# Layer 0 of a two-layer attention and expert kernel: a token list from one-hot products, and an expert stage written out with gathers

## The chip, the core and the metric

The kernel runs on one core of a Trainium2 chip. The metric is the device time of one execution in microseconds (us). Five engines work beside each other, each on its own list of instructions and in order: PE (TensorE, matrix products and transposes), DVE (VectorE), ACT (ScalarE), POOL (GpSimd, which also issues the indirect DMAs) and SP (SyncE, which issues the plain DMAs). They wait for each other through semaphores.

## What is computed

Two layers, each an attention block and a block of experts, on 8 sequences of 512 tokens with 256 features. The part that the change touches is the routing of layer 0 and its experts:

```python
logits = x @ gate_weight.T                      # 4096 tokens, 32 experts
probs = softmax(logits); topw, topi = top_k(probs, 8)
topw = topw / topw.sum(-1)
pos = running count of the tokens of that expert, minus 1
buf[e, pos] = x          # up to 256 tokens of each expert; later ones are dropped
gate, up = split(buf[e] @ gate_up[e].T)          # 192 columns each
eo = (silu(gate) * up) @ down[e].T
out[token] = sum over its 8 experts of topw * eo[e, pos]
x = x + tanh(g_ffn[0]) * out
```

Layer 1 has the same shape with 8 experts, the best 2 per token, 1024 rows per expert. The attention ahead of it (16 heads of width 16, causal in layer 0) feeds the routing through a layer norm.

## The kernel before

The program has five stages, one behind the other: `constants`, `attention` for layer 0, `experts0`, `attention` for layer 1, `experts1`. Between two stages all engines meet.

`attention` is software-pipelined over the 8 sequences (items). Its loop runs over `it`, from -3 on; in one turn of it the engines work on five items at once: scores, exponentials and values of item `it` (`cur`), the row maxima of item `it+1` (`nxt`), context and keys of `it+2` (`nn`), norm and queries of `it+3` (`n3`), and output projection, second norm and routing of `it-1` (`prev`). A turn has 64 steps `u`. In each step PE does one block of scores (`L629`, `L632`) and one block of maxima (`L616`, `L619`), and at the steps that the table `TRIPS` names one further job into one of two work banks: (kind, which item relative to `it`, part, half, bank). The order on each engine is fixed by the code, so whatever waits on an engine holds up all that stands behind it. PE may be two blocks of maxima ahead of DVE, which reduces them (`L763`).

On POOL a turn consists of `low` and `rest` (differences of 128x1024 blocks, `L980`, `L976`), `norm1` and `norm2` (the reciprocal roots of the two norms, `L963` to `L969` and `L985`, `L987`), and `scatter` (`L993`): for item `it-2` (`done`) 32 indirect DMAs in layer 0, each of which writes 128 token rows of 289 numbers (256 features, the token's number, 32 weights) to the slots of one of their 8 experts in the DRAM table `rows`. The list `cut` spreads the 32 over the turn: 4, 4, 8 ahead of `norm2`, then 16. DVE computes the slots in `route`, 16 links at steps 45 to 60. Slots that no token takes have to hold a harmless row, so SP fills the whole table `rows` and some spare rows of other tables at the end of turn -1 (`L515`, `L517`), and POOL waits for that before its first scatter.

`experts0` runs over 32 experts in a hardware loop of two experts per round (`pipeline`, L93). For each expert SP loads five pieces of weights and the expert's 256 rows from `rows` (`L1063` to `L1066`), PE transposes rows and weights (`turn`, `L1087` to `L1098`), multiplies (`up`, `L1109`; `down_`, `L1119`), and POOL adds the results to the residual in DRAM by two indirect DMAs with addition (`L1207`). Two adds may touch the same token, so `add` waits until those of the expert before have landed. PE's order is up of an expert, transposes of the next, down of the expert. DVE's is `hidden` (the product with the silu, `L1174`, `L1175`), `evac` of the next expert's transposes (`L1158`, `L1160`), `result` (`L1182`), and `gates` (token numbers and weights out of the rows, `L1168`, `L1169`), which waits for earlier adds, and SP's next load waits for `gates` (`w_done`).

## Time and profile before

| what | us |
|---|---|
| median of 3 runs (lowest, highest) | 2245.77 (2242.34, 2251.04) |
| the profiled execution, by its own time | 2248.58 |
| its span, first to last instruction | 2246.9 |
| last slot numbers of layer 0 (`L899`) | at 674.26 |
| last scatter of layer 0 (`L993`) | at 721.48 |
| first weight load of `experts0` (`L1063`) | at 730.27 |
| first load of `attention`, layer 1 (`L311`) | at 1032.75 |

Times in the rows are counted from the first instruction of the span. PE is busy for 83% of the span, DVE for 48%, ACT for 36%, POOL for 34%. The granted clock is given in parts of TensorE's upper level, 2.4 GHz; 0.50 is the lower level, 1.2 GHz. A share of busy time averages over stages with different limits, so the stages are read one by one.

### The profile page before, as it was taken

Reading aid. Unit: us, or ns where it says so; the run is one execution under the profiler, and the core shown is the slowest. Engines: PE = TensorE matmul, PEld = TensorE weight load, DVE = VectorE, ACT = ScalarE, POOL = GpSimd, SP = SyncE. Lnnn points to the kernel's source line nnn. Section 1 sums busy time; section 2 is a strip of 40 time slices with the busy share of each in tenths; the row PEclk is TensorE's granted clock in tenths of the full one; section 3 lists DMA queues with packets and bytes.
Section 4 is the critical chain, followed back from the end, with each engine's and each line's share of the span. In section 5 each row is a group of like instructions: output and inputs, shape, how many; then the busy total and the mean of one; then the engine's idle time right before and its main releaser. Section 6 shows DMA issues by size and latency. Waiting matters only on the chain. (4 is left out here: it accounts for less than half of the span.)

```text
span 2246.9 us, 30633 instructions
## 1 busy us (share of the span) xinstructions
PE 1855.2 (83%) x10235; PEld 1039.1 (46%) x10235; DVE 1076.5 (48%) x2838; ACT 807.7 (36%) x1652; POOL 761.1 (34%) x669
## 2 busy tenths in 40 slices
PE   2669999998960888883689999999992899999995
PEld 1335555555430656552233444444331466666664
DVE  3556766666630333334487788787731121221211
ACT  1235655554530222210246666666670111111110
POOL 1211257656676233331320133122113233333322
PEclk9889999999965898986899999999996899999998
DMA  3483455323100677763333343233112333333323
GB/s 92 158 247 116 134 182 177 107 74 80 32 20 1 188 190 182 191 180 74 114 111 96 103 136 97 79 122 107 54 42 89 90 75 76 76 73 71 71 31 94
DMA packets 219527, 237.52 MB, mean 106 GB/s; under 512 B 42513, under 2 KB 210240, under 8 KB 218503
## 3 DMA queue, kind: packets, MB, share of 16 engines
q1 hardware_dynamic: 182538, 192.19, 28.0%
q0 software_dynamic: 36864, 43.75, 9.8%
q8 instruction: 68, 1.11, 0.2%
q14 instruction: 57, 0.47, 0.1%
HBM read 164.96 MB, written 130.05 MB: 131 GB/s over the span
## 5 line engine op out<-in xcount | busy, mean ns | idle before, releaser
L763 DVE TENSOR_REDUCE nmx<-mxb 128x1 f32<-128x512 f32 (+3 forms) x1024 | 586.7, 585 | 263.9 <-PE mxb L619 151.0
L671 ACT ACTIVATE pt<-stb 128x512 f32<-128x512 f32 (+3 forms) x1024 | 497.9, 519 | 370.1 <-PE stb L632 203.3
L616 PE MATMUL mxb<-kst,qst 96*128 96x512 bf16 (+4 forms) x1024 | 355.4, 350 | 61.7 <-DVE nmx L763 52.4
L993 POOL DMA_INDIRECT rows<-rowb,idx x320 | 315.8, 987 | 186.9 <-DVE idx L899 94.3
L629 PE MATMUL stb<-qst,kst 99*128 99x512 bf16 (+4 forms) x1024 | 348.3, 347 | 19.2 <-DMA qst<-m3T 17.1
L643 PE MATMUL ob<-pt,va 128*32 128x512 f32 (+3 forms) x2048 | 233.7, 528 | 1.6 <-ACT pt L671 1.1
L1297 PE MATMUL e_h_bank<-e_xT,e_w 128*128 128x512 f32 x512 | 226.0, 600 | 6.1 <-ACT e_xT L1337 5.4
L1311 PE MATMUL e_y_bank<-e_w,e_h 128*128 128x256 f32 x1024 | 226.9, 379 | 0.0
L629 PEld LDWEIGHTS stb<-qst,kst 102*128 102x128 bf16 (+1 forms) x1024 | 100.0, 99 | 257.7 <-ACT pt L671 159.2
L1311 PEld LDWEIGHTS e_y_bank<-e_w,e_h 128*128 128x128 f32 x1024 | 192.9, 190 | 31.8 <-issue 7.2
L976 POOL TENSOR_TENSOR qk<-qk,parts 128x1024 f32<-128x1024 f32 x32 | 68.1, 2128 | 397.4 <-ACT qk L704 214.3
L1451 POOL DMA_INDIRECT x_after_l<-e_y,e_token x64 | 99.5, 1555 | 282.5 <-DVE e_y L1416 267.8
L616 PEld LDWEIGHTS mxb<-kst,qst 99*128 99x128 bf16 (+1 forms) x1024 | 101.3, 99 | 184.9 <-DVE nmx L763 125.4
L1207 POOL DMA_INDIRECT x_after_l<-e_y,e_token x64 | 99.2, 1550 | 205.6 <-issue 96.4
L1297 PEld LDWEIGHTS e_h_bank<-e_xT,e_w 128*128 128x128 f32 x512 | 97.7, 192 | 125.6 <-issue 125.0
L1346 ACT ACTIVATE e_h<-e_h_bank,e_b_e 128x512 f32<-128x512 f32 x64 | 44.0, 687 | 270.6 <-PE e_h_bank L1297 270.6
L1401 DVE TENSOR_SCALAR e_h<-e_h_bank,e_b_e 128x512 f32<-128x512 f32 x64 | 48.1, 751 | 171.4 <-PE e_h_bank L1297 171.4
L1412 DVE TENSOR_TENSOR e_y<-e_y_bank,e_b 128x512 f32<-128x512 f32 x32 | 22.1, 692 | 201.8 <-PE e_y_bank L1311 201.8
L619 PE MATMUL mxb<-hide_max,identb 128*128 128x128 bf16 x512 | 114.7, 225 | 0.0
L632 PE MATMUL stb<-hide_st,identb 128*128 128x128 bf16 x512 | 112.6, 222 | 0.0
L980 POOL TENSOR_TENSOR parts<-qk,parts 128x1024 bf16<-128x1024 f32 x32 | 68.0, 2126 | 108.7 <-DVE parts L758 108.7
L1109 PE MATMUL e_bank<-e_xT,e_guT 128*128 128x256 f32 x384 | 102.1, 421 | 0.8 <-ACT e_dnT L1139 0.8
(195 smaller groups left out, 2263.9 us busy)
## 6 DMA issues: line engine op xcount, KB each, us to landing
qk_parts<-parts SPq DMA_DIRECT2D x16, 1536.0 KB, 6.4
qst<-qk_parts SPq DMA_DIRECT2D x384, 64.0 KB, 2.2
kst<-qk_parts SPq DMA_DIRECT2D x384, 64.0 KB, 2.2
rows<-rows SPq DMA_DIRECT2D x16, 1060.0 KB, 7.0
e_w<-in_L_ffn_w SPq DMA_DIRECT2D x16, 1024.0 KB, 7.5
e_row<-rows SPq DMA_DIRECT2D x32, 289.0 KB, 4.8
crow<-in_ctx SPq DMA_DIRECT2D x16, 512.0 KB, 4.0
x_after_l<-xres SPq DMA_DIRECT2D x16, 512.0 KB, 3.3
```

The source lines that it names most:

```text
L616: last = pe.matmul(out[:, 0:nk], qst[par][0:rows_used, h, qt * P:(qt + 1) * P], kst[par][0:rows_used, h, 0:nk], start=True, stop=not causal)
L619: last = pe.matmul(out[:, nk - P:nk], c.identb[:, :], c.hide_max[:, :], start=False, stop=True)
L629: last = pe.matmul(out[:, q0:S], kst[par][0:ROWS, h, kt * P:(kt + 1) * P], qst[par][0:ROWS, h, q0:S], start=True, stop=not causal)
L632: last = pe.matmul(out[:, q0:q0 + P], c.identb[:, :], c.hide_st[:, :], start=False, stop=True)
L643: last = pe.matmul(ob[32 * j:32 * j + 32, q0:S], va[b % 3][:, kt, 4 * g + j, :], pt[:, 4 * (kt % 2) + j, q0:S], start=kt == 0, stop=kt == ...
L671: act.activation(pt[:, u % 8, q_from(kt):S], stb[(STEPS * b + u) % N_ST][:, q_from(kt):S], ACT.Exp, scale=SCALE).then_inc(s["st_free"], 1)
L763: dve.tensor_reduce(nmx[:, qt, h:h + 1], mxb[(STEPS * n + u) % N_MX][:, 0:k_to(qt)], AX.X, ALU.max, negate=True).then_inc(s["max_free"], 1)
L993: pool.indirect_dma_start(rows, bass.IndirectOffsetOnAxis(idx[b % 2][:, i, k:k + 1], 0), rowb[b % 2][:, i, :], None, bounds_check=LAST_ROW ...
L1109: last = pe.matmul(out, guT[par][:, ci, q, :], xT[par][:, ci, :], start=ci == 0, stop=ci == NC - 1)
L1297: last = pe.matmul(hb[q % 4][:, :], w1_s[par][:, ci, k * P:(k + 1) * P], xT[par][:, ci, blk * HALF:(blk + 1) * HALF], start=ci == 0, stop= ...
L1311: last = pe.matmul(yb[t][:, i * D:(i + 1) * D], h[blk][:, k, (2 * t + i) * P:(2 * t + i + 1) * P], w2_s[par][:, k, :], start=k == 0, stop= ...
L1451: pool.indirect_dma_start(x, bass.IndirectOffsetOnAxis(token[par][:, i:i + 1], 0), y[par][:, i, :], None, bounds_check=T + SPARE - 1, oob_ ...
```

## The change

Layer 0's tokens are no longer scattered to slots. Each item's normed rows and weights, 512 rows of 288 numbers, are stored in token order by one plain DMA into a DRAM table `table` (`store_rows`, on SP at the end of the turn of `prev`). The list of which token sits in which slot is built on the chip: for each of the four 128-token tiles of an item and each of the 8 choices, a one-hot row over the lower 7 bits of the slot number (`lo1`, 128x128) and a row over the upper bits holding the token's number plus one (`hv`, 128x64) are made by `one_hot`, 16 instructions for a tile; PE multiplies them in a new trip `list` (8 products of 64 columns into a work bank), and DVE adds the result to the list (`enlist`, three small instructions). The trips stand at steps 7, 24, 30 and 49 of the turn of `done`. `one_hot` runs on POOL in the places of the scatters; for two tiles of the last item it runs on DVE. A further turn is added for the last item's lists. `route` gets two more links. The fills of the slot table go; of the spare rows smaller pieces are written, one at the end of each of turns 0 to 3.

`experts0` is written out for 32 experts with constants in place of registers. POOL gathers the rows of an expert from `table` by two indirect DMAs, two experts ahead; token numbers come from the list and weights from the row itself, so `gates` is gone. There are three buffers of `row`, `y` and `dnT`, two of `h`. SP's load waits for the transposes of the expert before last. DVE does `evac` of the next expert first, then `hidden`, then `result`.

```diff
-        ITERATIONS = range(-3, B + 1)
+        ITERATIONS = range(-3, B + 2)
...
+            def store_rows(b):
+                sp.wait_ge(s["row_rdy"], b + 1)
+                sp.wait_ge(s["gate_rdy"], b + 1)
+                sp.dma_start(rows[rows_of(b), :].rearrange("(t p) w -> p t w", p=P), rowb[0][:, :, :]).then_inc(s["row_out"], 16)
...
-                if layer == 0 and it == -1:
-                    for at_ in range(SPARE, SLOTS, SPARE):
-                        sp.dma_start(rows[at_:at_ + SPARE, :], rows[0:SPARE, :]).then_inc(c.empty0, 16)
-                    for x in c.spares:
-                        sp.dma_start(x, rows[0:SPARE, 0:x.shape[1]]).then_inc(c.empty0, 16)
+                if layer == 0 and prev is not None:
+                    store_rows(prev)
+                if layer == 0 and 0 <= it < len(c.spares):
+                    dst = c.spares[it]
+                    sp.dma_start(dst, c.blank[0:dst.shape[0], 0:dst.shape[1]]).then_inc(c.empty0, 16)
...
+                elif kind == "list":
+                    dve_made = b == B - 1 and t % 2
+                    pe.wait_ge(s["oh_dve" if dve_made else "oh_pool"], made(b, t))
+                    for k in range(8):
+                        done = pe.matmul(out[:, 0:N_HI], lo1[t % 2][:, k, :], hv[t % 2][:, k, :], start=k == 0, stop=k == 7)
...
+                elif link == 15:
+                    last = dve.tensor_scalar(idx[0][:, :, :], k8[:, :, :], -1.0, NOWHERE, ALU.mult, ALU.add)
+                elif link == 16:
+                    dve.tensor_scalar(lo_u[:, :, :], idx[0][:, :, :], P - 1, None, ALU.bitwise_and)
...
+                    last = dve.tensor_scalar(hi_u[:, :, :], idx[0][:, :, :], 7, None, ALU.logical_shift_right)
+                else:
+                    wait(dve, s["oh_pool"], 4 * b)
+                    dve.tensor_copy(lo_f[:, :, :], lo_u[:, :, :])
+                    dve.tensor_copy(hi_f[:, :, :], hi_u[:, :, :]).then_inc(s["idx_rdy"], 1)
+                    dve.sem_inc(s["rchain"], 1)
...
+            def enlist(b, t):
+                got = bank_of("list", t)[:, 0:N_HI]
+                at = 4 * b + t
+                dve.wait_ge(full["list"], at + 1)
+                wait(dve, s["lchain"], at)
+                dve.tensor_scalar(part_[:, :], got, 0.0, float(P * at), ALU.is_gt, ALU.mult)
+                dve.tensor_tensor(listed[:, :], got, listed[:, :], ALU.add).then_inc(evac["list"], 1)
+                dve.wait_ge(evac["list"], at + 1)
+                dve.tensor_tensor(listed[:, :], listed[:, :], part_[:, :], ALU.add).then_inc(s["lchain"], 1)
...
-                    if 56 <= u < 61 and prev is not None:
+                    if 56 <= u < 45 + N_LINK and prev is not None:
                         route(prev, u - 45)
...
+            def one_hot(b, t):
+                pool.wait_ge(s["idx_rdy"], b + 1)
+                wait(pool, full["list"], 4 * b + t - 1)
+                for k in range(8):
+                    pool.tensor_scalar(lo1[t % 2][:, k, :], c.lanes[:, :], lo_f[:, t, k:k + 1], None, ALU.is_equal)
+                for k in range(8):
+                    last = pool.tensor_scalar(hv[t % 2][:, k, :], c.lanes[:, 0:N_HI], hi_f[:, t, k:k + 1], c.tok1[:, 0:1],
+                                              ALU.is_equal, ALU.mult)
+                last.then_inc(s["oh_pool"], 1)
...
+            def place(b, quarter):
+                if layer:
+                    scatter(b, NSCAT // 4 * quarter, NSCAT // 4 * (quarter + 1))
+                elif b < B - 1 or quarter % 2 == 0:
+                    one_hot(b, quarter)
+
...
                 if nn is not None:
                     low(nn, 0)
                 if done is not None:
-                    scatter(done, cut[0], cut[1])
+                    place(done, 0)
                 if n3 is not None:
                     norm1(n3)
                 if nn is not None:
                     rest(nn, 1)
                 if done is not None:
-                    scatter(done, cut[1], cut[2])
+                    place(done, 1)
                 if nn is not None:
                     low(nn, 1)
-                if done is not None and prev is not None:
-                    scatter(done, cut[2], cut[3])
                 if prev is not None:
                     norm2(prev)
                 if done is not None:
-                    scatter(done, cut[3] if prev is not None else cut[2], cut[4])
+                    place(done, 2)
+                    place(done, 3)
                 if n3 is not None:
                     rest(n3, 0)
...
-                wait_apart(sp, s["w_done"], at(1, n, -1), s["passed"])
...
+            for e in range(E0):
+                wait(sp, s["dn_full"], e - 1)
...
-                sp.dma_start(row[par][:, :, :], rows[bass.ds(e * CAP0, CAP0), :].rearrange("(t p) w -> p t w", p=P)).then_inc(rows_in[par], 16)
...
+                    sp.dma_start(gu_nat[par][p0:p0 + n_p, q, :], gate_up[e, f:f + n_p, :]).then_inc(weights_in[par], 16)
+                sp.dma_start(dn_nat[par][:, :, :], down[e].rearrange("(c p) f -> p c f", p=P)).then_inc(weights_in[par], 16)
+                if e % 2:
+                    for at_ in itertools.islice(fills, 1):
+                        sp.dma_start(rows_next[at_:at_ + SPARE, :], rows_next[0:SPARE, :]).then_inc(s["emptied"], 16)
...
-                up(cur)
-                if nxt:
-                    turn(nxt)
-                down_(cur)
-
-            pipeline(pe, E0, turn, iteration)
+            turn(0)
+            for e in range(E0):
+                up(e)
+                if e + 1 < E0:
+                    turn(e + 1)
+                down_(e)
...
-            def gates(n):
-
-                par = n[1]
-                e = n[0] * 2 + n[1]
-                dve.wait_ge(rows_in[par], n[0] * 16 + 16)
-                wait(dve, s["added"], at(16 * TILES, n, -16 * TILES))
-                dve.tensor_copy(token[par][:, :], row[par][:, :, D])
-                dve.tensor_copy(wcol[par][:, :].unsqueeze(2), row[par][:, :, bass.ds(e + (D + 1), 1)]).then_inc(s["w_done"], 1)
...
+                dve.wait_ge(s["silu_done"], e + 1)
+                dve.wait_ge(s["up_full"], 2 * e + 2)
+                wait(dve, s["y_full"], e - 1)
...
+                dve.wait_ge(s["y_full"], e + 1)
+                wait(dve, added[(e - 3) % 2], 16 * TILES * ((e - 3) // 2 + 1))
...
+                    last = dve.tensor_scalar(y[e % 3][:, i, :], y_b[:, i * D:(i + 1) * D], row[e % 3][:, i, D + e:D + e + 1],
...
-            def iteration(cur, nxt):
-                hidden(cur)
-                if nxt:
-                    evac(nxt)
-                result(cur)
-                if nxt:
-                    gates(nxt)
...
+            evac(0)
+            for e in range(E0):
+                if e + 1 < E0:
+                    evac(e + 1)
+                hidden(e)
+                result(e)
...
+            def gather(e):
+                wait(pool, s["y_done"], e - 2)
+                wait(pool, s["x_full"], e - 2)
...
+                    pool.indirect_dma_start(row[e % 3][:, i, :], None, table,
+                                            bass.IndirectOffsetOnAxis(token[:, TILES * e + i:TILES * e + i + 1], 0),
+                                            bounds_check=T + CAP0 - 1, oob_is_err=True).then_inc(rows_in[e % 3], 16)
+
+            def add(e):
+                if e > 0:
+                    pool.wait_ge(added[(e - 1) % 2], 16 * TILES * ((e - 1) // 2 + 1))
+                pool.wait_ge(s["y_done"], e + 1)
...
+                for i in range(TILES):
+                    pool.indirect_dma_start(x, bass.IndirectOffsetOnAxis(token[:, TILES * e + i:TILES * e + i + 1], 0), y[e % 3][:, i, :], None,
+                                            bounds_check=T + SPARE - 1, oob_is_err=True, compute_op=ALU.add).then_inc(added[e % 2], 16)
...
+            gather(0)
+            gather(1)
+            for e in range(E0):
+                if e + 2 < E0:
+                    gather(e + 2)
+                add(e)
```

Where the instructions stand. On POOL, one full turn of layer 0 with an item `done`; before, from the first `low` to the last scatter:

```order
L980 TENSOR_TENSOR parts<-qk,parts 128x1024
L993 DMA rows<-rowb_0,idx_0 8192x289 x4
L963 TENSOR_SCALAR rstd<-mv 128x4
L965 TENSOR_TENSOR rstd<-rstd,mhalf 128x4
L976 TENSOR_TENSOR qk<-qk,parts 128x1024
L993 DMA rows<-rowb_0,idx_0 8192x289 x4
L980 TENSOR_TENSOR parts<-qk,parts 128x1024
L993 DMA rows<-rowb_0,idx_0 8192x289 x8
L985 TENSOR_SCALAR rstdb<-mvb 128x4
L987 TENSOR_TENSOR rstdb<-rstdb,mhalf 128x4
L993 DMA rows<-rowb_0,idx_0 8192x289 x16
```

After, the same turn (lo and hv are `lo1` and `hv`):

```order
L1068 TENSOR_TENSOR parts<-qk,parts 128x1024
L1088 TENSOR_SCALAR lo_0_0<-lanes,lo_f 128x128 x8
L1090 TENSOR_SCALAR hv_0<-lanes,hi_f,tok 128x64 x8
L1051 TENSOR_SCALAR rstd<-mv 128x4
L1053 TENSOR_TENSOR rstd<-rstd,mhalf 128x4
L1064 TENSOR_TENSOR qk<-qk,parts 128x1024
L1088 TENSOR_SCALAR lo_1_0<-lanes,lo_f 128x128 x8
L1090 TENSOR_SCALAR hv_0<-lanes,hi_f,tok 128x64 x8
L1068 TENSOR_TENSOR parts<-qk,parts 128x1024
L1073 TENSOR_SCALAR rstdb<-mvb 128x4
L1075 TENSOR_TENSOR rstdb<-rstdb,mhalf 128x4
L1088 TENSOR_SCALAR lo_0_0<-lanes,lo_f 128x128 x8
L1090 TENSOR_SCALAR hv_0<-lanes,hi_f,tok 128x64 x8
```

The 32 indirect DMAs of a turn give way to four pairs of eight instructions; the pair of the third tile (step 30) stands right behind `norm2`.

On PE, steps 6 to 8 of the first turn with an item `done`; before:

```order
L643 MATMUL ob<-pt,va_0 32x512 x4
L629 MATMUL stb_0<-qst_0,kst_0 128x384
L632 MATMUL stb_0<-hide_st,identb 128x128
L616 MATMUL mxb_0<-kst_0,qst_0 128x512
L619 MATMUL mxb_0<-hide_max,identb 128x128
L629 MATMUL stb_0<-qst_0,kst_0 128x256
L632 MATMUL stb_0<-hide_st,identb 128x128
L616 MATMUL mxb_0<-kst_0,qst_0 128x128
L619 MATMUL mxb_0<-hide_max,identb 128x128
L565 MATMUL work_0<-ident,oT_0 128x128 x4
L629 MATMUL stb_0<-qst_0,kst_0 128x256
```

After:

```order
L682 MATMUL ob<-pt,va_0 32x512 x4
L668 MATMUL stb_0<-qst_0,kst_0 128x384
L671 MATMUL stb_0<-hide_st,identb 128x128
L655 MATMUL mxb_0<-kst_0,qst_0 128x512
L658 MATMUL mxb_0<-hide_max,identb 128x128
L638 MATMUL work_0<-hv_0,lo_0_0 128x64 x8
L668 MATMUL stb_0<-qst_0,kst_0 128x256
L671 MATMUL stb_0<-hide_st,identb 128x128
L655 MATMUL mxb_0<-kst_0,qst_0 128x128
L658 MATMUL mxb_0<-hide_max,identb 128x128
L599 MATMUL work_0<-ident,oT_0 128x128 x4
```

The list product stands between the score and maximum blocks of step 7 and those of step 8, ahead of the transposes of step 8.

On DVE in the expert stage, one expert in the loop before (ISA and REGISTER_ALU are waits and counters):

```order
L1174 TENSOR_TENSOR e_h<-e_bank,e_silu 128x256
L1175 TENSOR_TENSOR e_h<-e_bank,e_silu 64x256
L1157 ISA
L1158 COPY e_xT<-e_bank 128x512
L1159 REGISTER_ALU
L1160 COPY e_guT<-e_bank 128x384
L1182 TENSOR_SCALAR e_y<-e_bank,e_wcol,gates 128x256 x2
L1166 ISA
L82 ISA
L1168 CAST e_token<-e_row 128x2
L1169 ISA
L1169 COPY e_wcol<-e_row 128x2
```

After:

```order
L1248 COPY e_xT<-e_bank 128x512
L1250 COPY e_guT<-e_bank 128x384
L1256 TENSOR_TENSOR e_h<-e_bank,e_silu 128x256
L1257 TENSOR_TENSOR e_h<-e_bank,e_silu 64x256
L1263 TENSOR_SCALAR e_y<-e_bank,e_row,gates 128x256 x2
L1248 COPY e_xT<-e_bank 128x512
```

The copies of the next expert's transposes have moved ahead of the two products that make `e_h`, and the two instructions of `gates` are gone.

## Rows read from the trace of the kernel before

**Rows 1.** Windows, one steady turn, `experts0`: length, busy PE, PEld, DVE, ACT, POOL, clock, DMA.

```profile
335.00:405.00 70.00, 65.24 (x536) 37.91 (x535) 48.54 (x149) 38.67 (x90) 42.72 (x40) 0.98 0.49 152
...
745.00:1027.00 282.00, 232.41 (x1059) 161.84 (x1057) 97.89 (x252) 58.96 (x155) 98.95 (x64) 0.93 0.70 179
```

**Rows 2.** Timeline between layer 0's attention and experts: start, length, engine, line.

```profile
674.26 0.18 DVE L899 TENSOR_SCALAR idx<-k 128x32 uint32<-128x32 f32 x1
...
721.48 0.97 POOL L993 DMA_INDIRECT rows<-rowb,idx  x1 [0.31 <-issue]
...
730.27 2.07 SPq L1063 DMA_DIRECT2D e_gu_nat<-in_L_ffn_gate_up_proj  x4
```

**Rows 3.** SP's timeline in turn 0; then the table of waits, 140 to 200.

```profile
156.18 6.80 SPq L471 DMA_DIRECT2D qst<-qk_parts  x6
...
PE stb L629 <- DMA qst<-m3T: 17.1, 1, 17.1
```

**Rows 4.** Waits of DVE in turns with scatters: total, times, longest; timeline of PE.

```profile
DVE rowb L818 <- POOL rstdb L987: 25.6, 6, 4.9
...
371.16 0.34 PE L616 MATMUL mxb<-kst,qst 99*128 99x384 bf16 x1 [4.18 <-DVE nmx L763]
```

**Rows 5.** Timeline of one steady turn, around steps 7 and 30.

```profile
337.51 2.12 POOL L980 TENSOR_TENSOR parts<-qk,parts 128x1024 bf16<-128x1024 f32 x1 [2.90 <-DVE parts L758]
...
340.97 0.27 PE L629 MATMUL stb<-qst,kst 102*128 102x256 bf16 x1
...
363.30 0.37 DVE L811 BATCH_NORM_AGGREGATE mvb<-st6b 128x2 f32<-128x6 f32 x4
...
364.38 0.23 PE L629 MATMUL stb<-qst,kst 102*128 102x128 bf16 x1
```

**Rows 6.** POOL's small instructions: two from the timeline, three groups (count, busy, mean ns).

```profile
3.42 0.28 POOL L186 TENSOR_SCALAR_AFFINE_SELECT hide_st<-hide_st 128x128 bf16<-128x128 bf16 x1
3.67 0.28 POOL L188 TENSOR_SCALAR_AFFINE_SELECT hide_max<-hide_max 128x128 bf16<-128x128 bf16 x1
...
L980 POOL TENSOR_TENSOR parts<-qk,parts 128x1024 bf16<-128x1024 f32 x32 | 68.0, 2126 | 108.7 <-DVE parts L758 108.7
...
L987 POOL TENSOR_TENSOR rstdb<-rstdb,mhalf 128x4 f32<-128x4 f32 x16 | 16.7, 1041 | 1.3
...
L985 POOL TENSOR_SCALAR rstdb<-mvb 128x4 f32<-128x4 f32 x16 | 3.8, 238 | 86.8 <-DVE mvb L811 86.7
```

**Rows 7.** Timeline of PE, the rank products.

```profile
671.40 0.35 PE L598 MATMUL work<-sel,onesb 128*128 128x32 bf16 x7
```

**Rows 8.** Windows behind a stall of PE in another steady turn.

```profile
300.00:302.00 2.00, 0.67 (x6) 0.26 (x10) 1.30 (x6) 0.00 (x0) 1.80 (x2) 0.50 0.75 224
...
304.00:306.00 2.00, 2.00 (x8) 1.23 (x6) 0.81 (x2) 0.74 (x2) 1.66 (x2) 0.50 1.05 356
```

**Rows 9.** Timeline of POOL's adds in `experts0`, and the next stage's first load.

```profile
877.51 1.55 POOL L1207 DMA_INDIRECT x_after_l<-e_y,e_token  x1 [6.98 <-DMA x_after_l<-e_y,e_token]
...
885.89 1.55 POOL L1207 DMA_INDIRECT x_after_l<-e_y,e_token  x1 [4.98 <-issue]
...
1023.87 1.55 POOL L1207 DMA_INDIRECT x_after_l<-e_y,e_token  x1 [3.06 <-DMA x_after_l<-e_y,e_token]
...
1032.75 0.38 SPq L311 DMA_DIRECT2D pt<-in_L_xattn_Wq  x1
```

**Rows 10.** Timeline of one expert: PE's rows transposes and down product, DVE's products and copy.

```profile
867.86 0.60 PE L1087 MATMUL e_bank<-ident,e_row 128*128 128x128 f32 x4
...
868.45 0.41 DVE L1175 TENSOR_TENSOR e_h<-e_bank,e_silu 64x256 f32<-64x256 f32 x1
...
869.37 0.54 DVE L1160 COPY e_guT<-e_bank 128x384 f32<-128x384 f32 x1
...
869.39 2.48 PE L1119 MATMUL e_bank<-e_dnT,e_h 128*128 128x256 f32 x8
...
874.65 0.65 PE L1087 MATMUL e_bank<-ident,e_row 128*128 128x128 f32 x4
```

More of the change, by code:

```diff
@@ L223, in attention @@
     NOWHERE = NOWHERE0 if layer == 0 else NOWHERE1
[L224 removed]
+    N_LINK = 18 if layer == 0 else 16
     ROW_MASK = STACK
@@ L262, in attention @@
         rstd, rstdb = t_("rstd", [P, NT]), t_("rstdb", [P, NT])
-        rowb = [t_(f"rowb{i}", [P, NT, W]) for i in range(2)]
+        N_ROW = 2 if layer else 1
+        rowb = [t_(f"rowb{i}", [P, NT, W]) for i in range(N_ROW)]
         lgs, ex, rep = t_("lgs", [P, NT, E]), t_("ex", [P, NT, E]), t_("rep", [P, NT, E])
@@ L660, in _ @@
                         kind, k, t, part, _ = TRIPS[u]
-                        if item(it, k) is not None:
+                        if item(it, k) is not None and (kind != "list" or layer == 0):
                             trip(kind, item(it, k), t, part)
@@ L908, in _ @@
                         maxima(nxt, u)
+                    if layer == 0 and done is not None:
+                        if u in (7, 30) and done == B - 1:
+                            one_hot(done, (7, 30).index(u) * 2 + 1)
+                        if u in (8, 24, 30, 49):
+                            enlist(done, (8, 24, 30, 49).index(u))
                     if u < 3 and cur is not None:
```

274 lines of the change are left out of this document (147 added, 127 removed), and 1 row of the table TRIPS.

## The prediction

> **What bounds the kernel now.** I read the windows by stage first, then the timeline between stages, then the waits inside a turn and inside an expert. In a steady turn of layer 0's attention PE is busy 65.24 of 70.00 us at a granted clock of 0.98 [rows 1]: PE sets the pace there, and what makes it wait is paid in full. Between layer 0's attention and its experts almost only POOL works: the slot numbers of the last item are there at 674.26, the last scatter starts at 721.48, and the first weights are loaded at 730.27 [rows 2]. That is 56 us in which PE, DVE and ACT stand. In the expert stage PE is busy 232 of 282 us [rows 1], and the adds set the pace: one expert's first add starts at 877.51, the next one's at 885.89, after 4.98 us of idle time in which the add before landed [rows 9]. 282 us over 32 experts is 8.8 us each; 8.38 is the undisturbed period, and some are longer (6.98 of idle time in the row at 877.51).
>
> **The change, part by part.**
>
> *Fills.* SP's first stack load of turn 0 starts at 156.18, behind the issue of the fills, and PE then waits 17.1 us for a small transfer that stands behind them on SP [rows 3]. After the change a quarter or less of those bytes is written, in four turns. I take -17 us. Bounds: -19 (PE also loses clock there) and -12 (part of the wait turns up again behind the last piece).
>
> *norm2 no longer behind scatters.* In a turn DVE waits for POOL's `rstdb`, 25.6 us in six times, and PE with it, 4.18 us in the turn shown [rows 4]. The cause is the eight scatters ahead of `norm2`. In four turns (2 to 5) this reaches PE in full: 4 x 4.2 = -17 us.
>
> *The list trips on PE.* PE now waits for POOL's one-hot rows. Call X the time that POOL needs for one tile's 16 instructions. The trace has none like them. The nearest are the two selects over 128x128, 0.28 us each and starting 0.25 apart [rows 6]. Lower bound: the 4-column `tensor_scalar`, 0.238, less some overlap: 0.19 each, X = 3.0. Upper: the two-operand difference, 2.126 us for 1024 columns, 2.08 ns a column; 128 columns and 64 columns on top of 0.23 give 0.50 and 0.36, so X = 8 x 0.50 + 8 x 0.36 = 6.9. I take 0.27 each, near the select (the wider half has its width, the other is narrower but has two operations): X = 4.3.
> Step 7: POOL ends `low` at 337.51 + 2.12 = 339.63 and starts the first tile then; PE reaches the place, ahead of step 8's scores, at 340.97 [rows 5]. PE waits X - 1.3 = 3.0 us, in the four turns (2 to 5) that have a `low`.
> Step 30: DVE's means end at 363.30 + 0.37 = 363.67; `norm2` takes 0.24 + 1.04 [rows 6] and some signalling, so POOL starts the third tile at about 365.1; PE is at the place at 364.38 [rows 5]. PE waits X + 0.8 = 5.1 us, in six turns (2 to 7).
> Steps 24 and 49 have several us to spare. Waits: 4 x 3.0 + 6 x 5.1 = +42.6 us.
> Behind such a stop the granted clock is 0.50 for up to 6 us [rows 8], so half of that is lost; the stop of 4.18 cost some 2 to 3 us so. At step 30 of turns 2 to 5 a stop of that size was there already; new are four at step 7 and two at step 30: 6 x 2 = +12 us (bounds 0 and 18).
> The products: seven rank products with 32 columns take 0.35 us [rows 7], 0.05 each; 8 x 0.05 x 24 trips beside busy PE = +10 us. DVE's three enlisting instructions and two more links are small ones on an engine that is 70% busy; they hide behind PE. So does the row store: SP's queue is at step 53 then and has nothing due before step 6 of the next turn.
>
> *The tail.* After 674.26: the last item's route ends about 2 us later (its third-tile enlistment now stands on DVE ahead of `norm2_apply`), two links 0.9, POOL's first tile 4.3, its list 0.5, POOL's next tile 4.3 (its buffer comes free with the first list), list 0.5, two enlistments and the final pair 2.5, and for the meeting of the engines 6 of the 8.8 us from 721.48 to 730.27, since no scatter has to land: 21 us against 56, -35 us.
>
> *The expert stage.* Each add still waits until the one before has landed, so 3.4 us of issue and about 5 of landing stay: POOL's gathers fit into the landing. What goes is the wait of `gates` for older adds, so the 10 us periods should. PE's cycle gets longer: transposes start at 867.86, the down product at 869.39, the next transposes at 874.65 [rows 10], 6.8 us in all. Now `e_h` comes behind the copies: the second copy starts at 869.37 and takes 0.54; the products add 0.75 and the signal 0.2, so the down product can start at 870.9 instead of 869.4: a cycle of 8.3, as long as the adds' period. Two chains of equal length disturb each other; I take 8.5 us, 32 x (8.8 - 8.5) = -10. Bounds: -16 (8.3), and +16 where each wait of PE also costs about 1 us at the lower clock (9.3). Before, the next stage began at 1032.75, 8.9 us after the last pair of adds began, at 1023.87 [rows 9]; the semaphores cleared at the end add some 3: together -7 us.
>
> *Sum.* -17 - 17 + 42.6 + 12 + 10 - 35 - 7 = about -11.5 us against the profiled 2248.58: 2237. That execution is 2.8 us above the median of the runs, 2245.77, so I forecast **2234 us**, 0.5% faster.
>
> **Rivals.**
> 1. *POOL's small instructions are dear (slower).* Each tenth of a us in the mean of one is 1.6 us in X; PE's ten waits and the two tiles of the tail make 12 us of each us of X. The sum crosses zero at X = 5.3 (0.33 each) and 0.5% slower at X = 6.2 (0.39). At the upper bound, 6.9, it is -11.5 + 12 x 2.6 = +20: 2266. For it: each instruction reads a number per partition as operand, the second half two of them, which no POOL row shows. Against it: the selects. The Trainium skill (GPSIMD Engine Reference, 7. Performance pitfalls for Q7 kernels) puts many small reads at about 102 cycles each that do not overlap; by that page, at its 1.2 GHz, an estimate of 24 such reads is 2 us a tile and the result 2258, a rule against the change that no row here can test.
> 2. *PE is the bound of the expert stage.* If PE's waits for `e_h` lower the clock, the stage takes 9.3 us an expert: 23 us worse than forecast, 2257. For it: rows 8; against: 1.5 us is shorter than the stops seen there.
> 3. *The waits stay small.* If POOL overlaps its instructions (X = 3.0), the sum is -11.5 - 16 = -27, and with the adds at 8.3 -33: 2212. For it: the selects start closer than they last.
> 4. *The new turn does not shorten the tail*, because its lists run one behind the other with every hand-over at 2 us rather than 0.5: eight hand-overs, +12: 2246. Against it: in the expert stage the down product starts 0.5 us after the products that it waits for end (868.45 + 0.41 to 869.39, rows 10).
>
> **How the numbers follow.** Forecast and its near neighbours 0.42, rival 1 0.20, rival 2 0.10, rival 3 0.20, rival 4 0.08. X from 3.0 to 6.9 alone spans -16 to +31 around 2234; with the expert stage's -6 and +26 and half of each combined, 8 times in 10 between 2200 and 2268; the likeliest case's own range is 2222 to 2246. Within 0.5% (11 us) this kernel's time cannot be told from no change: 2234.5 to 2257. The forecast stands at that edge. Faster: rival 3 and 0.24 of the forecast's case, 0.44; same: the other 0.18 of it, rival 4 and half of rival 2, 0.31; slower: rival 1 and the other half of 2, 0.25.
>
> **What would show it.** Right: PE waits of about 3 us ahead of the list product at step 7 and 5 at step 30, once a turn, and the clock low behind them; turns 2 to 5 some 7 to 9 us longer than 70; first expert load some 15 to 20 us behind the last slot numbers; no 17 us wait near 157; adds 8.3 to 8.6 apart. Wrong: one-hot instructions over 0.33 us or under 0.2; a wait at step 24 or 49; POOL idle for DVE's result in the expert stage, which would put the bound on PE.

## Result: slower by 5%, and the profile after

The changed kernel takes 2367.15 us (median of 10 runs, 2354.11 to 2375.64) against 2247.81 us before: ratio 1.0522, 95% interval 1.0492 to 1.0551. The forecast was 2234 us, its range ended at 2268. The profiled execution of the changed kernel took 2371.37 us, span 2369.9. Three moments show where its 123 us of span more are:

| | before | after | difference |
|---|---|---|---|
| first weight load of `experts0`, that is constants and attention | 730.27 | 805.59 | +75.3 |
| from there to the first load of layer 1's attention | 302.5 | 344.7 | +42.2 |
| from there to the end of the span | 1214.2 | 1219.6 | +5.5 |

The last stretch is unchanged code; over the runs below it spans 1215 to 1223 us, so the 5.5 us are left out of the argument.

**Attention.** The windows of the changed kernel (length, then busy time of PE, PEld, DVE, ACT, POOL, with instructions; granted clock, DMA share, GB/s) answer to [rows 1]:

```profile
140.00:200.00 60.00, 59.36 (x483) 33.47 (x482) 41.04 (x102) 36.26 (x84) 9.75 (x6) 1.00 0.34 104
335.00:405.00 70.00, 49.98 (x406) 30.36 (x405) 35.99 (x109) 25.16 (x61) 44.41 (x71) 0.85 0.27 82
806.00:1150.00 344.00, 259.67 (x1088) 181.70 (x1088) 92.09 (x192) 62.07 (x161) 170.71 (x128) 0.85 0.62 155
```

The first line shows the gain that was forecast: where PE had waited 17.1 us for a transfer behind the fills [rows 3], it is now busy without a gap. The second shows the loss: in 70 us of the steady turns PE works 50 us (65 before) at a clock of 0.85 (0.98). What PE waits for stands in the page's groups (count, busy time, mean ns; idle time ahead of them):

```profile
L1088 POOL TENSOR_SCALAR lo<-lanes,lo_f 128x128 bf16<-128x128 bf16 x240 | 141.9, 609 | 64.2 <-DVE hi_f L955 63.3
...
L1090 POOL TENSOR_SCALAR hv<-lanes,hi_f,tok 128x64 bf16<-128x64 bf16 x240 | 136.5, 590 | 0.0
L638 PE MATMUL work<-hv,lo 128*128 128x64 bf16 x256 | 16.3, 220 | 149.2 <-POOL hv L1090 147.2
```

A one-hot instruction on POOL takes 0.61 or 0.59 us, not 0.27, and PE idles 147 us ahead of the list products. Rows picked from the timelines of PE (its list products with a wait) and of POOL:

```profile
433.31 0.59 PE L638 MATMUL work<-hv,lo 128*128 128x64 bf16 x8 [7.71 <-POOL hv L1090]
...
456.49 0.55 PE L638 MATMUL work<-hv,lo 128*128 128x64 bf16 x8 [1.94 <-POOL hv L1090]
...
473.19 0.58 PE L638 MATMUL work<-hv,lo 128*128 128x64 bf16 x8 [9.90 <-POOL hv L1090]
...
523.21 0.59 PE L638 MATMUL work<-hv,lo 128*128 128x64 bf16 x8 [7.71 <-POOL hv L1090]
```

```profile
444.36 2.13 POOL L1064 TENSOR_TENSOR qk<-qk,parts 128x1024 f32<-128x1024 f32 x1
446.47 4.91 POOL L1088 TENSOR_SCALAR lo<-lanes,lo_f 128x128 bf16<-128x128 bf16 x8
451.38 4.97 POOL L1090 TENSOR_SCALAR hv<-lanes,hi_f,tok 128x64 bf16<-128x64 bf16 x8
...
462.92 1.04 POOL L1075 TENSOR_TENSOR rstdb<-rstdb,mhalf 128x4 f32<-128x4 f32 x1
463.95 4.66 POOL L1088 TENSOR_SCALAR lo<-lanes,lo_f 128x128 bf16<-128x128 bf16 x8
468.59 4.45 POOL L1090 TENSOR_SCALAR hv<-lanes,hi_f,tok 128x64 bf16<-128x64 bf16 x8
```

The waits stand at steps 7, 24 and 30, and the fourth row is step 7 of the next turn. The third tile's rows start the moment `norm2` is done (463.95) and end at 473.04, where PE goes on. From step 7 of one turn to step 7 of the next pass 523.21 - 433.31 = 89.9 us instead of 70.

Over the whole of it, by SP's stores of the residual in turns 1 and 8 (at 239.26 and 653.52 before, at 214.86 and 752.17 after): the changed kernel is 24.4 us ahead at the first of them, takes 123.0 us longer between the two, and 23.3 us less from the second to the first weight load. That makes the +75.3.

**Between the stages**, in answer to [rows 2], the timeline of the tail:

```profile
781.02 0.18 DVE L948 TENSOR_SCALAR idx<-k 128x32 uint32<-128x32 f32 x1
...
781.84 1.54 DVE L964 TENSOR_SCALAR lo<-lanes,lo_f 128x128 bf16<-128x128 bf16 x8
781.90 4.87 POOL L1088 TENSOR_SCALAR lo<-lanes,lo_f 128x128 bf16<-128x128 bf16 x8 [7.11 <-DVE hi_f L955]
783.30 1.94 DVE L966 TENSOR_SCALAR hv<-lanes,hi_f,tok 128x64 bf16<-128x64 bf16 x8
...
801.52 0.58 PE L638 MATMUL work<-hv,lo 128*128 128x64 bf16 x8 [9.15 <-POOL hv L1090]
...
805.59 2.07 SPq L1164 DMA_DIRECT2D e_gu_nat<-in_L_ffn_gate_up_proj  x4
```

From the last slot numbers to the first weights pass 24.6 us (56 before). DVE, which makes two of these tiles, needs 3.4 us for one; POOL needs 9.3.

**The expert stage**, in answer to [rows 9, 10]: rows of two experts, picked from the timelines of POOL, PE, DVE and SP.

```profile
946.95 0.50 SPq L1168 DMA_DIRECT2D rows<-rows  x1
947.05 1.06 POOL L1280 DMA_INDIRECT e_row<-table,token  x1 [0.30 <-issue]
...
949.62 1.62 POOL L1289 DMA_INDIRECT x_after_l<-e_y,token  x1 [1.51 <-DVE e_y L1263]
951.55 1.58 POOL L1289 DMA_INDIRECT x_after_l<-e_y,token  x1 [0.31 <-issue]
953.43 1.09 POOL L1280 DMA_INDIRECT e_row<-table,token  x1 [0.30 <-issue]
954.83 1.06 POOL L1280 DMA_INDIRECT e_row<-table,token  x1 [0.30 <-issue]
954.87 1.10 PE L1179 MATMUL e_bank<-ident,e_row 128*128 128x128 f32 x4 [4.37 <-DMA e_row<-table,token]
...
961.18 0.99 DVE L1263 TENSOR_SCALAR e_y<-e_bank,e_row,gates 128x256 f32<-128x256 f32 x2 [2.67 <-PE e_bank L1213]
963.04 1.62 POOL L1289 DMA_INDIRECT x_after_l<-e_y,token  x1 [7.16 <-DVE e_y L1263]
...
970.81 1.62 POOL L1289 DMA_INDIRECT x_after_l<-e_y,token  x1 [1.51 <-DVE e_y L1263]
```

The adds hardly wait for the landing of the add before any more (9.7 us in four times in the whole stage; 81.2 in 14 before). POOL waits for DVE's results, 91 us in 21 times between 850 and 1110, and PE for gathered rows, 36.5 us in 11 times. The starts of the adds lie 13.4 us apart and then 7.8 (949.62, 963.04, 970.81); over the stage most are 7.8 to 9.7 apart, ten are 11.4 to 16.3, and the mean is 10.1 (8.8 before). The gather issued at 947.05 goes out beside a fill of 1 MB (`L1168`, 946.95), and PE gets its rows only at 954.87; the slowest gathers of the stage land after 9.1 us.

### The profile page after: what moved, and what is told of

Same layout as the page of the kernel before. It is cut to its first block and busy times, and to the rows that moved or that the text cites. A ratio compares the mean times of both kernels' runs of the same rounds, so it can differ in the third digit from the quotient of the medians.

```text
span 2369.9 us, 30483 instructions
## 1 busy us (share of the span) xinstructions
PE 1904.8 (80%) x10491; PEld 1073.9 (45%) x10491; DVE 1098.7 (46%) x2932; ACT 808.6 (34%) x1652; POOL 858.7 (36%) x960
## 5 line engine op out<-in xcount | busy, mean ns | idle before, releaser
L1536 POOL DMA_INDIRECT x_after_l<-e_y,e_token x64 | 99.4, 1554 | 281.9 <-DVE e_y L1501 267.2
L1088 POOL TENSOR_SCALAR lo<-lanes,lo_f 128x128 bf16<-128x128 bf16 x240 | 141.9, 609 | 64.2 <-DVE hi_f L955 63.3
L1289 POOL DMA_INDIRECT x_after_l<-e_y,token x64 | 102.1, 1596 | 147.0 <-DVE e_y L1263 117.7
L1090 POOL TENSOR_SCALAR hv<-lanes,hi_f,tok 128x64 bf16<-128x64 bf16 x240 | 136.5, 590 | 0.0
L638 PE MATMUL work<-hv,lo 128*128 128x64 bf16 x256 | 16.3, 220 | 149.2 <-POOL hv L1090 147.2
```

What stands on the lines that cost most here:

```text
L1088: pool.tensor_scalar(lo1[t % 2][:, k, :], c.lanes[:, :], lo_f[:, t, k:k + 1], None, ALU.is_equal)
L1090: last = pool.tensor_scalar(hv[t % 2][:, k, :], c.lanes[:, 0:N_HI], hi_f[:, t, k:k + 1], c.tok1[:, 0:1], ALU.is_equal, ALU.mult)
L1289: pool.indirect_dma_start(x, bass.IndirectOffsetOnAxis(token[:, TILES * e + i:TILES * e + i + 1], 0), y[e % 3][:, i, :], None, bounds_chec ...
```

## The experiments

All are edits of the changed kernel. The table gives what the profile of each showed: the first weight load of `experts0`, the length of that stage, and the time with the ratio to the kernel before (to its runs of the same session, with medians of 2246.8 to 2250.0 us).

| run | first load | stage | median, us | ratio, interval |
|---|---|---|---|---|
| before | 730.3 | 302.5 | 2247.8 | |
| after | 805.6 | 344.7 | 2367.2 | 1.0522, 1.0492 to 1.0551 |
| 1 later list products | 678.5 | 335.5 | 2234.2 | 0.9941, 0.9915 to 0.9968 |
| 2 rows on DVE | 686.7 | 326.1 | 2241.1 | 0.9964, 0.9934 to 0.9993 |
| 3 gather further ahead | 810.1 | 277.7 | 2306.8 | 1.0252, 1.0196 to 1.0308 |
| 4 hidden products first | 809.9 | 329.0 | 2356.6 | 1.0472, 1.0416 to 1.0528 |
| 5 constants | 785.4 | | 2346.0, one run | |
| 6 gather ahead, hidden first | 809.6 | 290.2 | 2308.4 | 1.0250, 1.0208 to 1.0291 |
| 7 as 2 and 6 | 684.9 | 278.4 | 2187.8 | 0.9734, 0.9697 to 0.9770 |
| 8 as 1 and 6, last item on DVE | 674.7 | 279.8 | 2174.4 | 0.9672, 0.9641 to 0.9702 |
| 9 fills in the attention | 807.6 | 284.1 | 2315.2 | 1.0291, 1.0252 to 1.0330 |
| 10 as 8, fills in the attention | 674.8 | 241.6 | 2139.4 | 0.9507, 0.9481 to 0.9534 |
| 11 as 10, copies first | 673.0 | 271.4 | 2166.1 | 0.9632, 0.9597 to 0.9667 |
| 12 constants, 64 columns | 830.6 | | 2379.8, one run | |

Runs 1 and 2 leave the expert stage as the change has it, and it took 335.5 and 326.1 us there, against 344.7: a difference of under some 20 us in that one column decides nothing by itself.

**1. Later list products.**

```diff
-    0: ("c", 2, 0, 0, 0), 1: ("c", 2, 1, 0, 1), 7: ("list", -2, 0, 0, 0), 24: ("list", -2, 1, 0, 1),
-    30: ("list", -2, 2, 0, 0), 49: ("list", -2, 3, 0, 0), 3: ("k", 2, 0, 0, 0), 4: ("k", 2, 0, 1, 0), 5: ("shift", 0, 1, 0, 1),
+    0: ("c", 2, 0, 0, 0), 1: ("c", 2, 1, 0, 1), 18: ("list", -2, 0, 0, 0), 24: ("list", -2, 1, 0, 1),
+    48: ("list", -2, 2, 0, 0), 59: ("list", -2, 3, 0, 0), 3: ("k", 2, 0, 0, 0), 4: ("k", 2, 0, 1, 0), 5: ("shift", 0, 1, 0, 1),
...
-                        if u in (8, 24, 30, 49):
-                            enlist(done, (8, 24, 30, 49).index(u))
+                        if u in (19, 25, 49, 60):
+                            enlist(done, (19, 25, 49, 60).index(u))
```

> Three of the four list products of a turn stand later on TensorE: at steps 18, 48 and 59 rather than 7, 30 and 49 (the second stays at 24), and the instructions of VectorE that take them go with them. GpSimd's work and its order stay. My theory: the time went into TensorE's waits for GpSimd's one-hot rows, 9.2 us a tile, and the half clock behind each wait. Then the 16 waits of turns 2 to 7 go but for a few us, the first expert load comes at 675 to 700 us rather than 805.6, and the kernel takes 2240 to 2265 us against 2367. The rival: the 37 us a turn that GpSimd now works delay whatever stands behind them on it (the low and rest parts of the next items' keys, the norms), so the waits only change their name: first expert load past 770, over 2330 us.

Measured: first load at 678.5, 127 us earlier, and 2234.2 us. The first load is where my theory had it (675 to 700), the kernel a little faster than it had (2240 to 2265). The window of a steady turn, and the waits of PE from 195 to 690 (total, times, longest):

```profile
335.00:405.00 70.00, 66.77 (x577) 38.80 (x575) 53.23 (x163) 39.01 (x90) 51.25 (x78) 1.00 0.41 124
```

```profile
PE work L638 <- POOL hv L1090: 39.3, 10, 10.9
```

POOL works more in this window (51.25 us) than in the changed kernel's, the instructions are as long (0.61, 0.58), and PE is at full clock. The waits fell by 108 us (147.2 to 39.3), and 19 us more came back with them. That is the clock: between the stores of turns 1 and 8, in which PE has 3342 instructions in either kernel, it is busy 381.85 us at a clock of 0.98 in run 1 and 409.67 us at 0.87 in the changed kernel. That stretch is 128.2 us shorter in run 1: 104.8 us less of these waits (112.7 to 7.9) and 27.8 us less work, of which other waits took back 4. The rival, that POOL's load would hold up what stands behind it, falls. The price of POOL's rows is paid only where PE reaches the product before they are there.

**2. All one-hot rows on DVE.**

```diff
+MADE_AT = {**{u: (0, (2 * u, 2 * u + 1)) for u in range(4)}, **{10 + i: (1, (i,)) for i in range(8)},
+           **{18 + i: (2, (i,)) for i in range(8)}, **{34 + i: (3, (i,)) for i in range(8)}}
...
+                        if u in MADE_AT:
+                            one_hot(done, *MADE_AT[u])
```

> All one-hot rows of layer 0 are made by VectorE, one or two pairs of instructions a step (3.4 us a tile, by the tiles that it makes in the last turn), none by GpSimd; the list products stay at steps 7, 24, 30 and 49. My theory (the price of the rows on GpSimd is what makes the waits): the waits at steps 7 and 30 go, VectorE's 47 busy us in 70 become 61, and the tail gets some 8 us shorter; first expert load at 670 to 700 us against 805.6, kernel 2235 to 2265 us. The rival that the list products and their short instructions are what costs, wherever the rows are made: first expert load past 770, over 2330 us. The rival that VectorE becomes the bound of a turn: turns of 76 us or more, first expert load near 720 to 740, 2285 to 2305 us.

Measured: 686.7 and 2241.1 us, with the products at their old steps. So it is POOL's price and not the trips as such. The DVE rival falls too: the first load is 33 us or more ahead of its 720 to 740. DVE's instructions are 0.29 and 0.32 us long in this kernel, half of POOL's.

**5 and 12. What the price consists of.** In run 5 the instructions compare with constants instead of a number per partition; in run 12 each 128-column comparison is besides split into two of 64 columns, the second with a multiplication by 1. Both kernels leave the lists empty, and every slot points to a spare row; so only the attention is read in them.

```diff
-                    pool.tensor_scalar(lo1[t % 2][:, k, :], c.lanes[:, :], lo_f[:, t, k:k + 1], None, ALU.is_equal)
+                    pool.tensor_scalar(lo1[t % 2][:, k, :], c.lanes[:, :], float(k), None, ALU.is_equal)
...
-                    last = pool.tensor_scalar(hv[t % 2][:, k, :], c.lanes[:, 0:N_HI], hi_f[:, t, k:k + 1], c.tok1[:, 0:1],
+                    last = pool.tensor_scalar(hv[t % 2][:, k, :], c.lanes[:, 0:N_HI], float(k), 0.0,
```

> GpSimd's sixteen instructions of a tile compare with constants written into the instruction instead of a number per partition, and the second half multiplies by the constant 0, so its lists stay empty and the slots that it should fill point to spare rows; shapes, types, counts, order and waits are those of the changed kernel. My theory: the operand per partition is what makes them 0.58 to 0.61 us, against 0.28 for the select over as many columns: with constants 0.25 to 0.32 us each, 4 to 5 us a tile, TensorE's waits for the rows 40 to 60 us instead of 147, first expert load at 715 to 745 us. The rival that the comparison on this shape and type costs it: 0.55 to 0.61 us each as now, the waits near 147 us, first expert load at 800 to 810.

> As the version with constants in GpSimd's instructions (its lists stay empty, the slots point to spare rows), and each of the eight 128-column comparisons in two of 64 columns, the second with a multiplication by 1. It measures the price by columns and by operation, which the constants left at 0.535 us for 128 columns with one operation and 0.441 for 64 with two. If the time goes by columns, 64 columns with one operation take 0.28 to 0.34 us and the second operation costs 0.10 or more; if it is a fixed price for each instruction, 0.42 to 0.50 us and the second operation next to nothing.

Measured, the groups of POOL in run 5 and then in run 12:

```profile
L1088 POOL TENSOR_SCALAR lo<-lanes 128x128 bf16<-128x128 bf16 x240 | 125.6, 535 | 78.2 <-DVE hi_f L955 68.3 <-PE work L638 0.9
L1090 POOL TENSOR_SCALAR hv<-lanes 128x64 bf16<-128x64 bf16 x240 | 102.3, 441 | 9.4
```

```profile
L1089 POOL TENSOR_SCALAR lo<-lanes 128x64 bf16<-128x64 bf16 x240 | 104.7, 436 | 8.2
...
L1088 POOL TENSOR_SCALAR lo<-lanes 128x64 bf16<-128x64 bf16 x240 | 91.7, 382 | 70.8 <-DVE hi_f L955 61.6 <-PE work L638 0.9
```

My theory, that the operands make up most of it, falls: without them 0.535 and 0.441 us remain of 0.609 and 0.590. Its rival, that they cost nothing, does not hold whole either: first load at 785.4, waits of 126.5 us. An operand per partition costs 0.074 us (0.609 - 0.535, and half of 0.590 - 0.441). Neither reading of run 12 fits alone: 64 columns with one operation take 0.382 us, so a column costs (0.535 - 0.382) / 64 = 2.4 ns, a second operation 0.05 (0.436 - 0.382), and some 0.23 is left that does not go by columns, if the two widths lie on a line. Run 5 also tests the forecast's slope: a tile is 8 x 0.074 + 8 x 0.149 = 1.8 us shorter, and the first load comes 20 us sooner, 11 us for each us of X (the forecast had 12).

**3, 4 and 6. The loop of the expert stage.** Run 3 gives the rows a fourth buffer and issues the gather one expert sooner; run 4 puts the hidden products ahead of the copies on DVE; run 6 does both.

```diff
-            for e in range(E0):
-                if e + 2 < E0:
-                    gather(e + 2)
+            gather(2)
+            for e in range(E0):
+                if e + 3 < E0:
+                    gather(e + 3)
                 add(e)
```

```diff
+                hidden(e)
                 if e + 1 < E0:
                     evac(e + 1)
-                hidden(e)
                 result(e)
```

> In layer 0's expert stage a fourth row buffer, and the gather of expert e+3 (not e+2) ahead of the add of expert e on GpSimd. My theory: the stage is bound by a loop through GpSimd's queue, in which an expert's result waits for the next expert's rows (TensorE turns those first), and their gather is issued only behind the add of two experts before: about 21 us for two experts. One expert further ahead the loop spans three experts, 7 to 8 us each, and the adds' own chain of issue and landing is the bound again: stage from the first weight load to the next stage's first load about 300 us against 344.7, adds 8.3 to 8.8 us apart and even, kernel 2320 to 2330 us against 2367. The rival that TensorE with its lower clock and the later hidden products is the bound: 335 to 345 us, kernel about 2365. The rival that gathers and adds slow each other's landing down: 330 or more, with the adds' landing as the wait.

> In layer 0's expert stage VectorE makes the hidden products of an expert ahead of the two copies of the next expert's transposes, as the kernel before has it; all else as in the changed kernel. My theory: TensorE's 21 us of waits for the hidden products stand beside the loop through GpSimd's queue, so little of them comes back: stage 335 to 345 us against 344.7, kernel 2357 to 2367 us. The rival that TensorE's own cycle (with the later hidden products and the clock that falls behind each wait) bounds the stage: 21 us and some clock come back, stage 310 to 320, kernel 2335 to 2343 us.

> Layer 0's expert stage with the gather one expert further ahead (fourth row buffer) and VectorE's hidden products ahead of the copies. With the gather ahead alone the period is 7.76 us and TensorE waits 0.87 us an expert for the hidden products. My theory: TensorE's cycle is the bound there, so 0.8 us an expert comes back: adds 6.9 to 7.2 us apart, stage 255 to 262 us against 277.7, kernel 2285 to 2292 us against 2307. The rival that the adds' own chain (3.5 us of issue and the landing of the last) is the bound already: stage 272 to 278, kernel 2300 to 2307 us, with GpSimd waiting for the landing in each expert.

Measured: run 3 shortens the stage by 67 us to 277.7, below the 300 expected; run 4 shortens it by 16 and the kernel by 10.5 (2367.2 to 2356.6), a step that the two intervals in the table do not part, and well short of the rival's 24 to 32. In its trace PE's waits for `e_h` between 850 and 1110 are gone (17.7 us in the changed kernel), and those for gathered rows have grown from 36.5 to 61.7: they only changed their name. So the loop through POOL's queue is the main cause, and most of PE's waits for `e_h` stood beside it. But run 6 missed: 290.2 us where I expected 255 to 262. The 24 us of PE's waits for `e_h` in run 3 turned into others. The waits of run 3, and then of run 6, from 850 to 1070:

```profile
POOL x_after_l L1289 <- DMA x_after_l<-e_y,token: 47.8, 24, 5.5
...
PE e_bank L1213 <- DVE e_h L1257: 23.8, 28, 0.9
```

```profile
POOL x_after_l L1289 <- DMA x_after_l<-e_y,token: 53.6, 19, 7.6
...
PE e_bank L1179 <- DMA e_row<-table,token: 33.2, 9, 6.6
```

The longest waits are now for landings of 8 to 9 us. That pointed at the fills, one behind the weights of every second expert. The kernel before has them there too, but loads its rows on SP's queue.

**7 and 8. Both causes away.** Run 7 is run 2 with the expert stage of run 6; run 8 is run 1 with it, and DVE makes all four tiles of the last item.

> All one-hot rows on VectorE, the gather one expert further ahead and the hidden products ahead of the copies. If the two causes are apart, their gains add: 2241 less the stage's 326 minus 255 to 278 us: 2170 to 2195 us. If rows gathered sooner meet the same DMA limit as the list stage's loads or the two gains overlap: over 2200.

> The list products at the later steps with GpSimd's rows, except for the last item, whose four tiles VectorE makes (3.4 us each, one behind the other); the gather one expert further ahead; the hidden products ahead of the copies. By the parts: 2234 less the stage's 335.5 minus 255 to 278 us, less 4 to 6 us of the tail: 2150 to 2173 us, 3.5 to 4.5% faster than the kernel before. If the parts stand in each other's way: over 2185.

Measured: 2187.8 and 2174.4 us, the latter 1.4 us above what was expected, since the stage took 279.8 us. The gains add, and both kernels are faster than the one before.

**9, 10 and 11. The fills.** The fifteen pieces leave the expert stage for SP's queue in turns 0 to 9 of the attention.

```diff
                 if nn is not None:
                     stack(nn, 1)
+                if layer == 0 and it >= 0:
+                    for dst in itertools.islice(c.fills, 1):
+                        sp.dma_start(dst, c.blank).then_inc(c.empty0, 16)
...
-                if e % 2:
-                    for at_ in itertools.islice(fills, 1):
-                        sp.dma_start(rows_next[at_:at_ + SPARE, :], rows_next[0:SPARE, :]).then_inc(s["emptied"], 16)
```

> The changed kernel with one thing moved: the fifteen pieces of 1 MB that write the empty rows of the next table leave the expert stage, where one stands behind the weights of every second expert, and go out in turns 0 to 9 of layer 0's attention, one or two a turn. My theory by now: the long period of every second expert (13.4 us against 7.8) has two causes that need each other: the order on GpSimd's queue, by which a gather goes out late, and the fill beside which that gather lands some 5 us later. Without the fill the gather lands in about 4 us, two experts take some 16 us rather than 21, the stage 265 to 285 us against 344.7, kernel 2290 to 2315 us if the attention hides the fills. The rival that the queue's order alone makes the loop: stage 330 to 345, kernel 2350 to 2370. The rival that the fills cost in the attention what they cost here: stage short, but first expert load 25 us or more behind 805.6.

> The version with the later list products, VectorE's rows for the last item, the gather one expert further ahead and the hidden products first, and the fifteen fills moved into the attention as well. There the stage took 279.8 us, with periods of 6.6 us and, beside each fill, longer ones in which an add or a gather landed late. My theory: without fills the periods are 6.6 to 7 us throughout, stage 240 to 252 us, kernel 2135 to 2150 us. The rival that the adds' own landing is the bound also without fills: 270 to 280 us, kernel 2165 to 2180.

> As the version with the later list products, the gather further ahead and the fills in the attention, but with VectorE's copies ahead of the hidden products as in the changed kernel. If TensorE's cycle is the bound once the fills are out of the way, it waits 0.87 us an expert for the hidden products again: period 7.5 to 7.8, stage 265 to 275 us, 20 to 30 us longer than with the hidden products first. If the adds' chain is the bound, no difference (within 6 us).

Measured: run 9, with nothing else changed, takes 61 us off the stage, and its slowest gather lands after 4.8 us (9.1 in the changed kernel). The attention hides the fills: first load 807.6 against 805.6. So the long period needs both, the late issue and the late landing; either alone away gives most of it back (277.7 or 284.1). In run 9 no expert's first add starts more than 9.4 us after the one before. The kernel's 2315.2 us lie at the upper edge of what I expected. Run 11 against run 10 then shows PE's cycle, which was hidden until now: 29.8 us of stage and 27 us of kernel. Waits of run 11 from 720 to 920, and POOL's timeline in run 10:

```profile
PE e_bank L1217 <- DVE e_h L1261: 22.5, 26, 0.9
```

```profile
764.65 1.62 POOL L1293 DMA_INDIRECT x_after_l<-e_y,token  x1 [0.30 <-issue]
766.58 1.56 POOL L1293 DMA_INDIRECT x_after_l<-e_y,token  x1 [0.31 <-issue]
768.45 1.09 POOL L1284 DMA_INDIRECT e_row<-table,token  x1 [0.30 <-issue]
769.84 1.05 POOL L1284 DMA_INDIRECT e_row<-table,token  x1 [0.30 <-issue]
771.20 1.62 POOL L1293 DMA_INDIRECT x_after_l<-e_y,token  x1 [0.30 <-issue]
```

In this stretch of run 10 POOL issues two adds and two gathers in 6.55 us (764.65 to 771.20) and waits for nothing. In most of its periods (22 of 31 are at most 6.8 us, the mean is 6.8) its issue is the bound now; between 720 and 900 it still waits 10.2 us in six times for a landing. This is the best version, inside what was expected of it: 2139.4 us, 4.9% faster than the kernel before.

## Why the prediction was wrong, step by step

- **The bound** of the attention was read rightly [rows 1]: PE sets the pace, and what it waits for was paid in full.
- **Fills, -17.** Right in kind, a little small: from 140 to 200 PE is busy 18.6 us more (40.77 before), and of the 24.4 us of lead at the store of turn 1 only 3.0 were there ahead of the fills (SP's load of `xin` at 92.42 against 95.43). That leaves 21, where the bounds ended at 19.
- **norm2, -17.** Right: DVE's 25.6 us of waits for `rstdb` [rows 4] are gone, and PE's waits for DVE's maxima from 195 on fell from 22.0 us to 5.1 (6.3 in run 1).
- **The list trips, +42.6: the step that failed.** The form of the waits was right: with the measured X of 9.3 us, X - 1.3 is 8.0 at step 7 (7.7 measured) and X + 0.8 is 10.1 at step 30 (9.9). Mis-sized was X, forecast as 4.3 with an upper bound of 6.9: in the ten places of the sum PE waited 90.8 us and not 42.6 (30.9 at step 7, 59.9 at step 30). I took the select of [rows 6] as the nearest row because it has the width; but a comparison of that width took 0.535 us even with a constant (run 5), against the select's 0.28. The upper bound, built from the difference by columns (2.08 ns each over 0.23), gave 0.50 and 0.36 and was near to what constants cost (0.535 and 0.441), but left out the second operation and the operands, which the text itself named as a risk. Steps 24 and 49 "have several us to spare" held for 49; at 24 PE waited 1.9 us in three turns and 0.3 in a fourth. And places were left out: step 7 of turns 6 and 7 (2.8 and 4.6 us) and turn 8, which lists an item too (8.4 at step 7, 12.7 at step 30). With the 21.8 us of the tail these are the 147.2.
- **The operands' share, and the engine.** The estimate worked out from the Trainium skill (GPSIMD Engine Reference, 7. Performance pitfalls for Q7 kernels) was 2 us a tile for the operands. Run 5 measured 1.8, which agrees in size; whether these operands are reads of the kind that it means, no run shows, and they were the smaller share of the 5.0 us by which X was short. The Trainium skill (GPSIMD Engine Reference, 4.1 Engine selection) sends elementwise work to VectorE, which run 2 and the tail bear out (3.4 us a tile against 9.3). The same row of the Trainium skill calls GpSimd roughly at line rate with one input; here a column cost POOL 2.4 ns, while DVE's whole instruction in the tail took 1.5 ns for each of its 128 columns (1.54 us for eight), and the measurement decides.
- **Clock behind the stops, +12.** A little small, and on stops half as long as they were: between the stores of turns 1 and 8 PE is busy 26.8 us more than before (409.67 against 382.86, at a clock of 0.87 against 0.96). With the products' 10 taken off, an estimate of 17 is left.
- **Products, +10.** Right: 8 products take 0.39 us at full clock in run 1, 24 trips 9.4 us.
- **Tail, -35.** Measured -31.4 (24.6 instead of 56). Two tiles of POOL cost 10 us more than forecast, so the hand-overs were put too high by 6.
- **Expert stage, -7: the second step that failed**, +42.2. "POOL's gathers fit into the landing" looked at POOL alone. PE turns the rows of expert e+1 ahead of the down product of e, so the result of e waits for the gather of e+1, which stands on POOL behind the add of e-2. That loop, add, gather, landing, transposes, down product, result, add, took 21.2 us for two experts (13.4 + 7.8). The end of the stage, for which 3 us more were put, takes 1.4 more (10.3 us from the last pair of adds to the next stage). The cost of the later hidden products was put at 1.5 us an expert and was 0.9 where it showed (run 11). The fills were never weighed against the gathers.
- **The rivals.** Rival 1 named the right mechanism and sign, with the point from which it decides (0.39 us an instruction), but ended at 2266 because X did. With X = 9.3 the sum's own slope gives -11.5 + 12 x 5.0 = +48, and with the expert stage's +42 in place of -7 about +98 of the 119 us measured; the 21 us of turn 8 are in neither. The loop through the gathers was no rival at all. Rivals 3 and 4 fell. Rival 2 was not the case in the changed kernel (run 4), and is what binds in run 11.

Left open: why the same expert stage took 326 to 345 us in three kernels. The difference lies in the periods of more than 10 us, ten in the changed kernel (140 us together) and nine each in runs 1 and 2 (121 and 116); what sets their number and length was not tested.

## What to carry to other kernels

Price an instruction that the trace does not show by its parts, on its own engine: arithmetic, width, a second operation, each operand per partition. And build the upper bound from all of them, not from the nearest row. When rows move from a plain load to a gather on another engine's queue, write the loop out once: behind what is it issued, what stands behind its landing, over how many experts does the loop run. A product that waits for another engine could stand late in the turn here at no cost that showed; that alone, without any instruction less, was worth 133 us here.

## What the runs showed of the hardware

- On POOL a comparison of bf16 columns with a number cost about 0.23 us plus 2.4 ns a column, 0.05 for a second operation and 0.074 for each operand per partition (from 64 and 128 columns, runs 5 and 12 against the changed kernel); in the tail of the changed kernel DVE did the same eight 128-column comparisons in 1.54 us, POOL in 4.87.
- A copy of 1 MB from DRAM to DRAM on SP's queue lengthened the landing of gathers issued beside it on POOL's queue to as much as 9.1 us, against at most 4.8 without it in run 9 (4.5 in run 10, 5.0 in run 11). In the attention the same copies cost nothing that these runs can measure.
